# Cross-attention and low-rank FFN on one core: a new order for VectorE and ScalarE, and fills spread over other slots

## Chip, cores, metric

One core of a Trainium2 chip. The metric is the device time of one execution in microseconds, the median of three runs. The engines are called TensorE (PE), VectorE (DVE), ScalarE (ACT), GpSimd (POOL) and SyncE (SP).

## The reference

`x` and `ctx` are [32, 64, 512]. Every batch row goes through a cross-attention with 16 heads, head width 8 and four channels per head, and then through a linear layer with a routed low-rank addend:

```python
x = x + attention(layernorm(x), ctx)
#   q, k, v = x Wq', c Wk', c Wv' + bias; each mixed over the 4 channels:
#   qh = qh + 0.1 * amp * einsum('bhsdi,hij->bhsdj', qh, interference)
#   scores = einsum('bhqdm,bhkdm->bhqkm', qh, kh) / sqrt(8); softmax over the keys
#   out = einsum('bhqkm,bhkdm->bhqdm', softmax, vh) -> Wo' + bo
x = x + ffn(layernorm(x))
#   h @ W' + b + (h @ A[:r]') @ B[:, :r]', with r in (8, 16, 32, 64) picked per token
#   by the largest of four gate scores h @ gate_w' + gate_b
```

## The kernel before

Everything is fp32. A product that has to be exact to fp32 is made of three products of a high part (ScalarE copies it, rounded, out of PSUM) and a low part (VectorE subtracts the high part: `lo_part`, L763).

**Groups and steps.** The 32 batch rows form 8 groups of 4 (256 tokens, two tiles of 128). A group has 8 steps u (a batch row by half of the heads). Group 0 is `ZERO`, groups 1 to 6 are the usual ones (called middle groups here), group 7 is `FINAL`; a prologue (`BEFORE`) prepares the weights and group 0, a tail (`AFTER`) finishes group 7.

**A step on TensorE** (L1219 to L1274), in this order: score product `s_max` for the row maxima; the fills of `slots[0][u]`; `probs_v`, the probabilities of the step before by its values, into `o_ps`; `turn`, a transpose of the maxima `top`; the fills of `slots[1][u]`; the second score product `s_exp`, begun with `shift`, which subtracts the maxima.

**A step on VectorE** (L990 to L1026): `top` (maxima of `s_max`, L995); `turn_lo` (low part of an attention output); `next_x` (Newton steps and normalisation of the next layer norm); its half of the fills of `slots[0][u]`; `shift` from `turn` (L1005, L1009); `out_norm`, the normaliser (reciprocal L927 and product `o_sb` L929); `routing`, some 14 small operations; `norms` (statistics) and its half of the fills of `slots[1][u]`. **On ScalarE** (L654 to L676): seeds of 1/sqrt, high parts of the fills, the exponential `prob` (L668), `turn_out` (high part of `o_sb`, so it waits for `out_norm`), and a share of the masks (L616, L619).

**Fills** are the pieces of the linear work, and the tables of slots say in which step each is done: `c`, `x`, `h` transposes of context, first and second normalised input (tile 0 or 1; `H0` is group 7's own tile 0), `q`, `k`, `v` projections, `o` output projection, `xa` (`X0`) low-rank product and gate scores, `xt` (`T0`) its transpose after the routing, `f0` to `f3` quarters of the last linear layer (each ends with a low-rank addend that needs the low part of `xt`), `Wo`, `Wf` transposes of weights. All go through two PSUM banks in turn, by their position in the order: a fill waits until VectorE or ScalarE has drained the one two places before it (`bank_drained`, L1094).

The order of each engine is written out by hand; there is no planner. SyncE loads `c_in` and `x_in` for two groups ahead (L378 to L385) and stores `y`.

Of the kernel before, what the change touches and what calls it, by code (L numbers as in the profile page):

```python
# [33 lines left out]
P = 128  # L34
# [5 lines left out]
def xattn_ffn(nc, x, ctx, wq, bq, wk, bk, wv, bv, inter, amp, wo, bo, wf, bf, la, lb, gw, gb, out):  # L40
# [28 lines left out]
    ZERO_SLOTS = ((("Wo0", "v0"), ("v1",), ("c0", "c1"), ("k1",), ("q0",), ("q1",), ("Wf0",), ("Wf2",)),  # L69
                  (("Wo1",), ("Wo2", "Wo3"), ("k0",), ("x0", "x1"), ("k2",), ("k3",), ("Wf1",), ("Wf3",)))  # L70
    LAST_SLOTS = ((("o0",), ("v1",), ("h0",), ("h1",), ("xt", "f0"), ("f1",), ("f2",), ("X0",)),
                  (("v0",), ("o1",), (), ("xa",), (), ("O0",), ("H0",), ("f3",)))

# [95 lines left out]
    with ExitStack() as stack:  # L169
# [120 lines left out]
        hi_made = sem("hi_made")  # L290
        bank_drained = [sem(f"bank_drained{i}") for i in range(2)]
# [212 lines left out]
        def _(act):  # L504
# [27 lines left out]
            def hi_part(it, name, dst):  # L532
# [3 lines left out]
                if name[0] in "hH":  # L536
                    j = int(name[1])
                    nc.scalar.activation(hT[:, :, j * P:(j + 1) * P], src, ACT.Copy)
# [100 lines left out]
            def seeds(it, u):  # L639

                g = it.g
                if it is FINAL:
                    if u in (1, 2):
                        seed_rstd(1, g - 1, (u - 1,), u - 1)
                    elif u == 6:
                        seed_rstd(1, g, (0,), 1)
                elif u == 3 and it.post:
# [6 lines left out]
            def iteration(it):  # L654
                g = it.g
                for u in range(UG):
# [15 lines left out]
                    if not first and not last_unit:  # L672
                        pu = (u - 1) % UG
                        turn_out(g * UG + u, pu % 2, pu // 2)
                    if u != 1:
# [12 lines left out]
        def _(dve):  # L688
# [252 lines left out]
            def norms(it, u):  # L941
# [14 lines left out]
                elif it is ZERO and u == 1:  # L956
# [14 lines left out]
            def next_x(it, u):  # L971

                if it is FINAL:
                    if u in (1, 2):
                        ln_rstd(1, it.g - 1, (u - 1,), u - 1)
                        if u == 1:
                            dve.wait_ge(fill_done, it.done(it.names[0]))
                        ln_apply(1, it.g - 1, x1, hn, (u - 1,), u - 1)
# [11 lines left out]
            def iteration(it):  # L990
                g = it.g
                for u in range(UG):
# [5 lines left out]
                    if not (isinstance(g, int) and g == 0 and u < 2):  # L998
                        turn_lo(g * UG + (u - 1), u % 2, (u - 2) % UG // 2)
                    next_x(it, u)  # L1000
                    for name in it.slots[0][u]:
                        do_fill(it, name)
# [8 lines left out]
                    last.then_inc(shift_done, 1)  # L1011
                    if not (isinstance(g, int) and g == 0 and u == 0):
# [3 lines left out]
                    if "X0" in it.slots[0][u]:  # L1016
                        routing(it, "X0")
# [305 lines left out]
```

## Time and profile before

| | |
|---|---|
| median of three runs | 538.14 us (536.99 to 539.67) |
| profiled execution: time, span | 538.49 us, 536.7 us |
| TensorE busy, matmuls | 494.5 us (92%), 7018 |
| VectorE, ScalarE, GpSimd busy | 406.4, 239.1, 143.5 us |
| mean granted clock of TensorE | 0.99 |
| chain that ended last | TensorE 77%, VectorE 17%, ScalarE 3% |

Matmuls are pipelined and overlap, so a busy TensorE isn't TensorE at its peak; what counts here is where it waits and for whom.

### The profile page before, as it was taken

How to read it: one execution, taken by the hardware profiler on the slowest of the kernel's cores; microseconds unless marked ns; L12 is line 12 of the kernel's file. 1: busy time of each engine (PE TensorE's matmuls, PEld its weight loads, DVE VectorE, ACT ScalarE, POOL GpSimd, SP SyncE). 2: the span in 40 equal slices, each digit the busy share in tenths (PEclk: the TensorE clock that was granted, in tenths of full speed). 3: DMA queues.
4: the chain of work that ended last, by engine and by line, in shares of the span. 5: the costliest groups of instructions: out<-in, count | busy, mean ns of one | idle time of the engine just before them, and what ended most of it. 6: DMA issues, size and time to landing. Idle time of an engine off the chain costs nothing.

```text
span 536.7 us, 16028 instructions
## 1 busy us (share of the span) xinstructions
PE 494.5 (92%) x7018; PEld 432.1 (81%) x7018; DVE 406.4 (76%) x946; ACT 239.1 (45%) x515; POOL 143.5 (27%) x126
## 2 busy tenths in 40 slices
PE   4998797999999999999999999999999999967876
PEld 4986686788987889788987988788987998757755
DVE  4668858987788877887788777887788786877753
ACT  1553555446433663356325563266433653343311
POOL 1168204051231504070323303070404223040010
PEclk9999999999999999999999999999999999989997
DMA  7901200020010200020011101020010001000011
GB/s 245 333 4 41 79 2 2 2 80 2 1 42 4 79 1 11 32 81 2 1 42 41 42 2 40 1 81 2 2 42 2 3 1 42 1 1 2 2 40 39
DMA packets 12636, 19.77 MB, mean 37 GB/s; under 512 B 3540, under 2 KB 3540, under 8 KB 12568
## 3 DMA queue, kind: packets, MB, share of 16 engines
q1 hardware_dynamic: 9344, 12.47, 6.9%
q10 hardware_dynamic: 3224, 6.29, 3.4%
q8 instruction: 55, 0.90, 0.7%
q14 instruction: 13, 0.11, 0.1%
HBM read 14.57 MB, written 4.19 MB: 35 GB/s over the span
## 4 chain that ended last, share of the span: by engine, by line
PE 77%; DVE 17%; ACT 3%; issue 1%; DMA 1%; DVEq 0%; ACTq 0%
PE fill L1075 42%; PE s_exp L1270 9%; PE o_ps L1207 5%; PE o_ps L1214 4%; PE s_exp L1267 3%; DVE v_blk L800 3%; PE fill L1167 3%; DVE rden L927 2%; PE s_max L1231 2%; PE turn L1247 2%; DVE top L995 2%; DVE shift L1009 2%; PE s_max L1068 1%; DVE oT_lo L763 1%; DVE actT_lo L763 1%
## 5 line engine op out<-in xcount | busy, mean ns | idle before, releaser
L668 ACT ACTIVATE prob<-s_exp 128x1024 f32<-128x1024 f32 x64 | 65.9, 1030 | 166.5 <-PE s_exp L1270 166.5
L427 POOL TENSOR_TENSOR k_top<-qk,chan_mask 128x1024 fp32r<-128x1024 f32 x31 | 58.7, 1894 | 177.8 <-ACT qk L545 139.4
L995 DVE TENSOR_REDUCE top<-s_max 128x16 f32<-128x1024 f32 x64 | 77.7, 1214 | 17.0 <-PE s_max L1231 16.8
L1270 PE MATMUL s_exp<-qk_masked 64*128 64x128 f32 x1024 | 72.2, 281 | 0.0
L480 POOL TENSOR_TENSOR x_y<-x_y,bf_row 128x512 f32<-128x512 f32 x16 | 20.5, 1282 | 172.2 <-DVE x_y L877 137.1
L1270 PEld LDWEIGHTS s_exp<-qk_masked 64*128 64x128 f32 x1024 | 63.2, 190 | 0.0
L927 DVE RECIPROCAL rden<-o_ps 128x128 f32<-128x128 f32 x64 | 61.3, 958 | 1.9
L616 ACT ACTIVATE qk_masked<-qk,chan_mask 128x256 f32<-128x256 f32 x124 | 55.8, 502 | 0.0
L545 ACT ACTIVATE qk<-fill,bqk 128x256 f32<-128x256 f32 x64 | 28.6, 471 | 59.3 <-PE fill L1075 59.3
L1005 DVE TENSOR_SCALAR shift<-turn 128x128 bf16<-128x128 f32 x64 | 18.4, 288 | 39.9 <-PE turn L1247 39.6
L1207 PE MATMUL o_ps<-prob,ones 128*32 128x128 f32 x1024 | 41.2, 279 | 1.0 <-ACT prob L668 0.9
L1214 PE MATMUL o_ps<-prob,v_blk 128*32 128x64 f32 x2048 | 40.3, 219 | 0.0
L1075 PE MATMUL fill<-cT_hi,wT_k_hi 128*128 128x256 f32 x128 | 38.6, 302 | 1.2 <-DVE cT_lo L763 1.2
L1009 DVE SCALAR_TENSOR_TENSOR shift<-turn,shift 8x128 bf16<-8x128 f32 x128 | 36.5, 285 | 3.1
L1075 PE MATMUL fill<-actT_hi,wT_q_hi 128*128 128x256 f32 x128 | 37.5, 293 | 1.0 <-DVE actT_lo L763 1.0
L1267 PE MATMUL s_exp<-shift,pick 64*128 64x128 bf16 x512 | 25.9, 220 | 12.2 <-DVE shift L1009 11.3
L1214 PEld LDWEIGHTS o_ps<-prob,v_blk 128*32 128x32 f32 x2048 | 36.7, 110 | 0.0
L1075 PE MATMUL fill<-cT_lo,wT_k_hi 128*128 128x256 f32 x128 | 36.0, 281 | 0.0
L1075 PE MATMUL fill<-actT_lo,wT_q_hi 128*128 128x256 f32 x128 | 35.9, 281 | 0.0
L1075 PE MATMUL fill<-cT_hi,wT_k_lo 128*128 128x256 f32 x128 | 35.9, 280 | 0.0
L1075 PE MATMUL fill<-actT_hi,wT_q_lo 128*128 128x256 f32 x128 | 35.9, 280 | 0.0
L1267 PEld LDWEIGHTS s_exp<-shift,pick 64*128 64x128 bf16 x512 | 14.8, 95 | 25.6 <-DVE shift L1009 15.9
(183 smaller groups left out, 1247.5 us busy)
## 6 DMA issues: line engine op xcount, KB each, us to landing
c_in<-in_ctx_dram SPq DMA_DIRECT2D x7, 512.0 KB, 3.6
x_in<-in_x_dram SPq DMA_DIRECT2D x7, 512.0 KB, 3.6
out_dram<-x_y SPq DMA_DIRECT2D x7, 512.0 KB, 2.8
qk<-in_L_xattn_Wk_dram ACTq DMA_DIRECT2D x1, 1024.0 KB, 6.1
qk_masked<-in_L_xattn_Wq_dram ACTq DMA_DIRECT2D x1, 1024.0 KB, 9.9
v_blk<-in_L_xattn_Wv_dram ACTq DMA_DIRECT2D x1, 1024.0 KB, 14.0
hT_xbo<-in_L_xattn_Wo_dram ACTq DMA_DIRECT2D x1, 1024.0 KB, 16.4
x_y<-in_L_ffn_W_dram ACTq DMA_DIRECT2D x1, 1024.0 KB, 19.6
```

Source lines behind the costliest of these rows:

```text
L427: nc.gpsimd.tensor_tensor(k_top[b % 2][:], k_sb[par][:, :, toks].unsqueeze(2).broadcast_to([P, KC, M, S]), chan_mask[:].unsqueeze(1).unsqu ...
L545: last = nc.scalar.activation(dst[:, kb, :], bank[:, kbl * GT:(kbl + 1) * GT], ACT.Identity, bias=bqk[:, w, kb:kb + 1])
L616: return nc.scalar.activation(k_chan[b % 2][:, :, part], k_sb[par][:, :, toks], ACT.Copy, scale=chan_mask[:, part:part + 1])
L668: nc.scalar.activation(prob[:].rearrange("p a b c n -> p (a b c n)"), s_exp[:].rearrange("p a b c n -> p (a b c n)"), ACT.Exp, scale=SCALE)\
L927: nc.vector.reciprocal(rden[:], o_den.rearrange("p (a s) -> p a s", a=2)).then_inc(rden_done, 1)
L995: nc.vector.tensor_reduce(top[:, :, 0:2 * M], s_max[:].rearrange("p r k m s -> p r (k m) s"), AX.X, ALU.max)\
L1009: last = nc.vector.scalar_tensor_tensor(shift[r0 + 32:r0 + 32 + 2 * M, :], turn[r0:r0 + 2 * M, 0:P], -1.0, shift[r0:r0 + 2 * M, :], ALU.mu ...
L1075: last = mm(dst, a(i_), b(j_), start=(c == 0 and n_ == 0), stop=(c == KC - 1 and n_ == 2 and not more))
L1207: mm(o_den[strip, :], ones[:, window], prob[:, r, kbl, mp, :], start=(mp == 0), stop=(mp == 1), skip_group_check=True, tile_position=(0, s ...
L1214: last = mm(o_num[strip, a * S:(a + 1) * S], v_blk[:, b, h, window], prob[:, r, kbl, mp, a * S:(a + 1) * S], start=False, stop=(mp == 1), ...
L1267: mm(s_exp[:, r, kbl, mp, :], pick[rows, n:n + NE], shift[rows, :], start=(kbl == 0 and mp == 0), stop=False, skip_group_check=True)
L1270: last = mm(s_exp[:, r, kbl, mp, :], k_chan[b % 2][rows, kb, 2 * mp:2 * mp + 2].rearrange("p m s -> p (m s)"), q_par[b % 2][rows, kb].rear ...
```

## The change

Three things are moved.

- **Slots.** In group 0 `Wf0` goes from step 6 to step 2, `k0` and `k1` to `k3` go one place later, and `k3` takes the place of `Wf0`. In the last group step 4 gives `xt`, `f0` to step 5, `f0` to `f2` go one step later, and `X0` shares step 7 with `f2`. Two fills are begun ahead of their slots (`LAST_BEGUN`): the first tile of `xa` in step 2, half of the products of `f0` in step 4. In the tail `T0`'s low part comes behind the normaliser.
- **VectorE's order.** `turn_lo` comes behind the shift (except in step 1, and step 5 of the last group). Behind the shift too: `f` fills of the first slot, `v0` in group 0, `h1` in the last group. Fills of `x0`, `x1`, `h0`, `h1`, `H0` in the second slot come straight behind the shift, ahead of `out_norm`. Newton steps and normalisation for group 1 go from step 1 of group 0 to step 2. In the last group those of the second tile go behind the shift, and the routing goes behind the shift of step 4.
- **ScalarE's order.** In the last group the seeds of 1/sqrt are made at the end of a step, behind `turn_out`, ahead of the masks, instead of at the start of the next. A new semaphore `h_made` counts the copies into `hT`, so that `xa` waits for these alone and not for the high part behind them.

```diff
              (("v0",), ("c0", "o1"), ("x1", "k0"), ("k1",), ("h0", "h1"), ("k2",), ("f0", "f1"), ("f3",)))
-    ZERO_SLOTS = ((("Wo0", "v0"), ("v1",), ("c0", "c1"), ("k1",), ("q0",), ("q1",), ("Wf0",), ("Wf2",)),
-                  (("Wo1",), ("Wo2", "Wo3"), ("k0",), ("x0", "x1"), ("k2",), ("k3",), ("Wf1",), ("Wf3",)))
-    LAST_SLOTS = ((("o0",), ("v1",), ("h0",), ("h1",), ("xt", "f0"), ("f1",), ("f2",), ("X0",)),
+    ZERO_SLOTS = ((("Wo0", "v0"), ("v1",), ("c0", "c1"), ("k0",), ("q0",), ("q1",), ("k3",), ("Wf2",)),
+                  (("Wo1",), ("Wo2", "Wo3"), ("Wf0",), ("x0", "x1"), ("k1",), ("k2",), ("Wf1",), ("Wf3",)))
+    LAST_SLOTS = ((("o0",), ("v1",), ("h0",), ("h1",), (), ("xt", "f0"), ("f1",), ("X0", "f2")),
                   (("v0",), ("o1",), (), ("xa",), (), ("O0",), ("H0",), ("f3",)))
+    LAST_BEGUN = {2: ("xa", (0,)), 4: ("f0", (0, 1))}
+    LAST_ROUTED = 4
...
                     j = int(name[1])
-                    nc.scalar.activation(hT[:, :, j * P:(j + 1) * P], src, ACT.Copy)
+                    nc.scalar.activation(hT[:, :, j * P:(j + 1) * P], src, ACT.Copy).then_inc(h_made, 1)
                 nc.scalar.activation(dst, src, ACT.Copy).then_inc(hi_made, 1)
...
                 if it is FINAL:
-                    if u in (1, 2):
-                        seed_rstd(1, g - 1, (u - 1,), u - 1)
-                    elif u == 6:
-                        seed_rstd(1, g, (0,), 1)
-                elif u == 3 and it.post:
+                    return
+                if u == 3 and it.post:
                     seed_rstd(1, g - 1)
...
                         turn_out(g * UG + u, pu % 2, pu // 2)
+                    if it is FINAL and u in (0, 1):
+                        seed_rstd(1, g - 1, (u,), u)
+                    elif it is FINAL and u == 5:
+                        seed_rstd(1, g, (0,), 1)
                     if u != 1:
...
                     ln_stats(0, g + 1, x_sb)
-                elif it is ZERO and u == 1:
+                elif it is ZERO and u == 2:
                     ln_rstd(0, g + 1)
...
                 if it is FINAL:
-                    if u in (1, 2):
-                        ln_rstd(1, it.g - 1, (u - 1,), u - 1)
-                        if u == 1:
-                            dve.wait_ge(fill_done, it.done(it.names[0]))
-                        ln_apply(1, it.g - 1, x1, hn, (u - 1,), u - 1)
+                    if u == 1:
+                        ln_rstd(1, it.g - 1, (0,))
+                        dve.wait_ge(fill_done, it.done(it.names[0]))
+                        ln_apply(1, it.g - 1, x1, hn, (0,))
                     elif u == 6:
...
                         .then_inc(max_done, 1)
-                    if not (isinstance(g, int) and g == 0 and u < 2):
+                    turned = not (isinstance(g, int) and g == 0 and u < 2)
+                    turn_first = u == 1 or it is FINAL and u == 5
+                    if turned and turn_first:
                         turn_lo(g * UG + (u - 1), u % 2, (u - 2) % UG // 2)
                     next_x(it, u)
+                    after_shift = [name for name in it.slots[0][u]
+                                   if name[0] == "f" or it is ZERO and name == "v0" or it is FINAL and name == "h1"]
                     for name in it.slots[0][u]:
-                        do_fill(it, name)
+                        if name not in after_shift:
+                            do_fill(it, name)
...
                     last.then_inc(shift_done, 1)
+                    if it is FINAL and u == 2:
+                        ln_rstd(1, g - 1, (1,), 1)
+                        ln_apply(1, g - 1, x1, hn, (1,), 1)
+                    if it is FINAL and u == LAST_ROUTED:
+                        routing(it)
+                    turns_next = any(name in ("x0", "x1", "h0", "h1", "H0") for name in it.slots[1][u])
+                    if turns_next:
+                        for name in it.slots[1][u]:
+                            do_fill(it, name)
+                    for name in after_shift:
+                        do_fill(it, name)
+                    if turned and not turn_first:
+                        turn_lo(g * UG + (u - 1), u % 2, (u - 2) % UG // 2)
                     if not (isinstance(g, int) and g == 0 and u == 0):
...
                         routing(it)
-                    if "X0" in it.slots[0][u]:
-                        routing(it, "X0")
                     urgent = u in (1, 5) if it is FINAL else any(name[0] in "cxhfW" for name in it.slots[1][u])
...
                         norms(it, u)
-                    for name in it.slots[1][u]:
-                        do_fill(it, name)
-                    if "xa" in it.slots[1][u]:
-                        routing(it)
+                    if not turns_next:
+                        for name in it.slots[1][u]:
+                            do_fill(it, name)
+                    if "X0" in it.slots[0][u]:
+                        routing(it, "X0")
                     if urgent:
...
             turn_lo(NG * UG - 1, 0, BG - 1)
-            do_fill(FINAL, "T0")
             out_norm(NG * UG)
             turn_lo(NG * UG, 1, BG - 1)
+            do_fill(FINAL, "T0")
             for name in AFTER.names:
...
-            def out_products(j, bank):
+            def out_products(j, bank, chunks=range(KC)):
                 tok, cols = slice(j // 2 * P, (j // 2 + 1) * P), slice(j % 2 * (DM // 2), (j % 2 + 1) * (DM // 2))
-                for c in range(KC):
+                for c in chunks:
                     three(bank[:, 0:DM // 2], lambda i_: actT[i_][:, c, tok], lambda j_: wT["f"][j_][:, c, cols], c, more=True)
...
+                if part is None and it is FINAL:
+                    for begun, chunks in LAST_BEGUN.values():
+                        if begun == name:
+                            part = tuple(range(chunks[-1] + 1, TT if name == "xa" else KC))
                 if it.free(name) > 0 and (part is None or part[0] == 0):
...
                 elif name in ("xa", "X0"):
-                    for i in low_rank_tiles(it, name):
-                        made, turned = (it, "H0") if name == "X0" else post_tile(it, "h", i)
-                        pe.wait_ge(hi_made, made.split(turned))
+                    for i in low_rank_tiles(it, name) if part is None else part:
+                        h_group = it.g if name == "X0" else it.g - 1
+                        pe.wait_ge(h_made, h_group * TT + (i + 1))
                         for c in range(KC):
...
                                       start=(c == 0), stop=(c == KC - 1))
+                    if part is not None and part[-1] < TT - 1:
+                        return
                 elif name in ("xt", "T0"):
...
                             pe.wait_ge(bank_drained[made.bank(turned)], made.drained(turned))
-                    out_products(j, bank)
+                    out_products(j, bank, range(KC) if part is None else part)
+                    if part is not None and part[-1] < KC - 1:
+                        return
                     if j == 0:
...
                         do_fill(it, name)
+                    if it is FINAL and u in LAST_BEGUN:
+                        do_fill(it, *LAST_BEGUN[u])
                     pe.wait_ge(shift_done, g * UG + (u + 1))
```

## Rows read from the trace of the kernel before

**Rows 1.** Windows: start:end, length, busy PE, PEld, DVE, ACT, POOL, clock, DMA.

```profile
39.00:97.10 58.10, 48.48 (x749) 41.36 (x749) 43.35 (x87) 28.97 (x60) 21.51 (x16) 1.00 0.09 29
156.10:215.10 59.00, 58.13 (x858) 50.76 (x857) 46.82 (x111) 27.68 (x61) 16.67 (x12) 1.00 0.08 27
451.20:506.00 54.80, 44.93 (x669) 37.24 (x671) 42.43 (x101) 21.34 (x48) 8.39 (x6) 0.97 0.03 12
475.00:479.00 4.00, 3.66 (x40) 3.20 (x44) 2.30 (x4) 1.26 (x3) 0.80 (x1) 0.60 0.02 4
484.20:485.85 1.65, 0.11 (x2) 0.00 (x0) 1.49 (x13) 1.65 (x4) 0.00 (x0) 1.00 0.00 0
```

**Rows 2.** Waits of TensorE: us in total, times, longest us.

```profile
PE s_exp L1267 <- DVE shift L1009: 11.3, 8, 4.3
```

**Rows 3.** Timeline of VectorE in group 0: start, length, operation, idle before.

```profile
47.03 1.29 DVE L695 BATCH_NORM_STATS2 st<-x_in 128x6 f32<-128x512 f32 x2 [0.53 <-DMA x_in<-in_x_dram]
...
48.63 1.19 DVE L995 TENSOR_REDUCE top<-s_max 128x16 f32<-128x1024 f32 x1
50.45 1.73 DVE L800 TENSOR_TENSOR v_blk<-fill,bv_row 64x256 f32<-64x256 f32 x4 [0.63 <-PE fill L1075]
...
55.55 0.15 DVE L708 TENSOR_TENSOR half_vr<-rstd 128x2 f32<-128x2 f32 x1
...
57.33 1.22 DVE L995 TENSOR_REDUCE top<-s_max 128x16 f32<-128x1024 f32 x1
```

**Rows 4.** Timeline of TensorE in group 0.

```profile
60.09 0.36 PE L1075 MATMUL fill<-cT_hi,wT_k_hi 128*128 128x256 f32 x1 [1.16 <-DVE cT_lo L763]
...
61.67 0.40 PE L1267 MATMUL s_exp<-shift,pick 64*128 64x128 bf16 x8
...
67.14 0.40 PE L1267 MATMUL s_exp<-shift,pick 64*128 64x128 bf16 x8
...
69.74 0.36 PE L1075 MATMUL fill<-actT_hi,wT_q_hi 128*128 128x256 f32 x1 [1.01 <-DVE actT_lo L763]
...
93.77 0.40 PE L1267 MATMUL s_exp<-shift,pick 64*128 64x128 bf16 x8 [0.92 <-DVE shift L1009]
```

**Rows 5.** Groups of VectorE instructions by shape, middle groups: busy us, mean ns.

```profile
L927 DVE RECIPROCAL rden<-o_ps 128x128 f32<-128x128 f32 x48 | 46.0, 958 | 1.5
...
L763 DVE TENSOR_TENSOR actT_lo<-fill,actT_hi 128x512 fp32r<-128x512 f32 x24 | 15.8, 679 | 0.0
```

**Rows 6.** Timeline of TensorE in a middle group (156 to 215).

```profile
175.26 0.66 PE L1135 MATMUL fill<-ident,xn 128*128 128x128 f32 x4 [0.31 <-DVE cT_lo L763]
...
193.52 2.00 PE L1167 MATMUL fill<-agT,hT_xbo 128*128 128x68 f32 x16 [0.33 <-DVE actT_lo L763]
```

**Rows 7.** Timeline of ScalarE: same middle group, and the last group.

```profile
192.53 0.62 ACT L539 ACTIVATE actT_hi<-fill 128x512 fp32r<-128x512 f32 x1
...
478.86 1.30 ACT L616 ACTIVATE qk_masked<-qk,chan_mask 128x256 f32<-128x256 f32 x3
```

**Rows 8.** Timeline of TensorE in the last group.

```profile
475.27 0.61 PE L1267 MATMUL s_exp<-shift,pick 64*128 64x128 bf16 x8 [4.35 <-DVE shift L1009]
...
486.06 0.41 PE L1172 MATMUL fill<-ident,hT_xbo 128*128 128x128 f32 x2 [1.75 <-DVE hT_xbo L828]
...
490.43 0.40 PE L1267 MATMUL s_exp<-shift,pick 64*128 64x128 bf16 x8 [1.01 <-DVE shift L1009]
...
510.22 0.40 PE L1267 MATMUL s_exp<-shift,pick 64*128 64x128 bf16 x8
```

**Rows 9.** Timeline of TensorE in the tail.

```profile
513.03 0.47 PE L1075 MATMUL fill<-wT_o_hi,oT_hi 128*128 128x512 f32 x1 [1.47 <-DVE oT_lo L763]
...
518.50 0.50 PE L1075 MATMUL fill<-wT_o_hi,oT_hi 128*128 128x512 f32 x1 [1.15 <-DVE oT_lo L763]
...
525.97 1.95 PE L1167 MATMUL fill<-agT,hT_xbo 128*128 128x68 f32 x8 [1.27 <-ACT actT_hi L539]
```

**Rows 10.** Timeline of VectorE in the tail.

```profile
516.30 0.29 DVE L763 TENSOR_TENSOR xaT_lo<-fill,xaT_hi 128x128 fp32r<-128x128 f32 x1 [3.41 <-ACT xaT_hi L569]
```

More of the change, by code:

```diff
@@ L290, in xattn_ffn @@
         hi_made = sem("hi_made")
+        h_made = sem("h_made")
         bank_drained = [sem(f"bank_drained{i}") for i in range(2)]
```

## The prediction

> **What bounds the kernel now.** I read the busy time by stage first, then what TensorE waited for, then the timelines of the stages with waits. By stage [rows 1]: in one of the six middle groups TensorE is busy 58.13 of 59.00 us, so an order can win at most 0.87 us there. In group 0 it is busy 48.48 of 58.10, in the last group 44.93 of 54.80: almost 10 us of idle time each. The waits name the main cause [rows 2]: the second score product stands 11.3 us, in 8 places, behind `shift` of VectorE. So VectorE's order, not its amount of work (43.35 of 58.10 us in group 0), sets these two stages, and the tail behind the last step is a chain of single waits [rows 9, 10].
>
> I work out the new start of the same instruction step by step (step u of a group is one pass of the unit loop); the difference to its old start is the gain so far. Work that only moves within TensorE keeps its old length.
>
> **Group 0, part by part.** In step 0 the eviction of `v0` goes behind the shift. That frees TensorE early, but the gain is lost again: VectorE then waits for the DMA of `x_in`, which ends at 47.03 as before, and the maximum of step 1 still starts at 48.63 [rows 3]. What lies ahead of that DMA (the SyncE queue, GpSimd's residual add) isn't touched. In step 1 `v1`'s product is earlier, so its eviction of 1.73 us follows the maximum at 49.8 instead of 50.45 [rows 3]: gain 0.65.
>
> Step 2: Newton steps and normalisation stood between 55.55 and 57.33, 1.78 us ahead of the maximum [rows 3]; they go to the end of step 2. The maximum starts at 57.33 - 0.65 - 1.78 = 54.9. It ends at 56.0, the low parts of `c0` and `c1` follow without `turn_lo`, each about 0.6 (one is 0.68 long, they overlap a little [rows 5]), and the shift of 0.9 ends at 58.1. `k0`, which waited 1.16 us and started at 60.09 [rows 4], isn't there any more: four transposes of `Wf0` fill the place, in the shadow of the low parts. With `k0` the second scores began at 61.67 [rows 4]; now at 58.1: gain 3.5.
>
> Step 3 gives some of it back. VectorE now has behind the shift `turn_lo` (0.2), the reciprocal of 0.96 us [rows 5] with its product (1.25 in all), the low part of `Wf0` (0.6) and the moved 1.78: its maximum starts at 61.85, TensorE's `turn` waits for it until 63.1, and behind it `x0`, `x1`, the shift and the second scores start at 64.45 instead of 67.14 [rows 4]: gain 2.7. `k0` lies in this step ahead of `turn` and is what TensorE does meanwhile.
>
> Step 4: the low parts of `x0` and `x1` go ahead of the normaliser, so `q0` no longer waits 1.01 us at 69.74 [rows 4]; its bound is TensorE's own scores at 65.55 plus 0.4: 65.95, gain 3.8. Steps 4 and 5 are TensorE's own work, before and after.
>
> Steps 6 and 7: before, each held two transposed weights, with little for TensorE to do, and their low parts ahead of the shift. Now `k3` replaces `Wf0`, and the old `turn_lo` (0.8 and more with its wait for ScalarE) is behind the shift. Second scores of step 6: 84.4, gain 4.2. In step 7 one weight's low part is still ahead of the shift, but is ready when `turn` is: 89.2 instead of 93.77 [rows 4]. **Group 0: -4.6 us.** The mapped keys are evicted later by one step; GpSimd's masking for group 1 then ends about 6 us before it is read, so the move costs nothing. `x_in` for group 2 is loaded behind the later normalisation, but is read 25 us after.
>
> **Middle groups.** Only the order matters here. Two waits stand in each, six times over: `x1`'s transposes 0.31 us behind the low part of `c1`, and the low-rank product 0.33 behind the low part of `h0` [rows 6]. Without `turn_lo` (which waits for ScalarE) ahead, the low part of `c1` starts as soon as its high part is there: 0.3 us. At `h0` I take almost nothing: its low part is earlier, but `h1`'s high part ends on ScalarE only at 192.53 + 0.62 = 193.15 [rows 7], its low part runs to 193.8, then come `turn_lo` and 1.25 us of normaliser; the next probabilities-by-values product waits for that until 195.3, against 195.45 before; the maximum behind it ends at 196.4, and `turn` starts within 0.05 us of its old time. Sum 0.36 x 6: **-2.2 us**; bounds 0 and 0.87 x 6 = 5.2.
>
> **Last group.** Step 2: the second tile's Newton steps and normalisation go behind the shift, and ScalarE's seed comes ahead of its masks. `shift` then waits for the low part of `h0` alone, from 471.4; the second scores start at 472.6 instead of 475.27, with the first low-rank tile in the gap: 2.6. The old wait of 4.35 us [rows 8] was followed by 4.00 us at a granted clock of 0.60 [rows 1]: at most 1.6 us were lost to it (4.00 x 0.40), of which I take 1.0, as the products of steps 2 and 3 fill only part of it. Without a long wait I let the clock stay at 2.4 GHz. Gain 3.6.
>
> Step 3: `h1`'s low part is behind the shift, but the second low-rank tile needs ScalarE's copy of `h1`, behind 1.3 us of masks [rows 7]: second scores 478.2, gain 4.5. Step 4: the wait of 1.75 us for the routing at `xt` [rows 8] goes, as does half of `f0`; second scores at 483.05 instead of 490.43 [rows 8]: gain 7.4, most of it work put off. Step 5 gets it back with a new wait. Routing (1.65 us [rows 1]) now runs behind step 4's shift, and the normaliser behind it ends at 486.1. ScalarE waits for that in `turn_out`, then makes 1.2 us of masks and only then `xt`'s high part; VectorE's low part ends at 488.3. TensorE, through with `f0`'s products at 485.85, stands some 2.5 us ahead of the low-rank addend, and everything behind it (`turn`, `O0`) waits too. Gain after step 5: 5.2. Step 6 loses part of the old wait for `H0`: 6.3. Step 7 takes `f2` in: its second scores start at 505.9 instead of 510.22 [rows 8]: gain 4.3.
>
> **Tail.** The first half of `o1` waited 1.47 us for `turn_lo` [rows 9]; it still does, as routing of `X0` (about 1.5) is ahead: 509.2, gain 3.8. Then the normaliser no longer stands behind `T0`'s low part at 516.30, which idled 3.41 us first [rows 10]: TensorE's wait of 1.15 us at 518.50 [rows 9] falls to 0.4: gain 4.6. Last, the low-rank product at 525.97 waited 1.27 us for ScalarE's second copy of `h1` [rows 9] and now waits for the first one alone: 0.5. **Last group and tail: -5.1 us.**
>
> **Sum.** 4.6 + 2.2 + 5.1 = 11.9; the profiled execution took 538.49 us (span 536.7 and 1.8 around it), so 526.6. The median of the runs is 538.14, within their spread.
>
> At the clock a row and a rule can be set side by side. The stretch behind the wait of 4.35 us shows 0.60, some of it at 1.2 and some at 2.4 GHz, while group 0 with all its waits kept 1.00 [rows 1, 8]. The Trainium skill, TensorE: Matmul & The Clock Gate, section HAM oscillation, says that a kernel whose bursts are parted by waits falls back to the half clock and pays at every burst; this trace agrees for the one long wait. By it the new wait of step 5 would cost up to 1.6 us more, 528.2; that is half of the first rival.
>
> **Rivals.**
> First, the clock falls in step 5 or at the wait of 1.9 us ahead of `o1`, and the middle groups give nothing. The new 2.5 us lies between waits that did nothing and the one that did. Price: 4.00 x (1 - 0.60) = 1.6 us at most for each fall, 2.2 for the middle groups: 529 to 532.
>
> Second, more is gained: all 0.87 us of the middle groups (-3.0) or the wait of step 5 mostly hidden (-2): 521.5 to 524.5. Against it: `turn` of step 5 in the middle groups is held by the maximum.
>
> Third, the edit only moves the waits: each stage's gain is eaten by VectorE in the next, as step 3 of group 0 eats 0.8. For that about 9 of 11.9 us must go: 535.5 to 541. Against it: VectorE has 12 us of idle time in each middle group [rows 1].
>
> Fourth, slower: low parts of `h0` and `h1` ahead of the normaliser make VectorE the bound in step 5 of all six middle groups. In the working above `h1`'s high part at 193.15 [rows 7] just costs TensorE the 0.4 us that `h0` gives it; beyond that each microsecond of lateness costs six. To end above 541.2 it must eat 11.9 us and 2.7 more, 14.6 over six groups: 2.4 us in each, on top of the 0.4. `h1`'s high part stands ahead of the exponential in ScalarE's order, and the change puts nothing ahead of it, so I see no source for that much.
>
> **How the numbers follow.** Forecast, 524.5 to 529: 0.60. First rival, with slips of the same size in the last group, 529 to 535.4: 0.21. Second: 0.10. Third: 0.05, of which nearly all within 0.5% (2.7 us, about what a measurement can tell here). Fourth: 0.04. Faster 0.91, same 0.05, slower 0.04. The range leaves out the third and fourth (0.09) and the ends of the first two: 522 to 532.
>
> **What would show it.** In group 0 the score product of group 1 starts near 90.3 instead of 94.87; the waits on `shift` sum to about 2.5 us instead of 11.3; no Newton step ahead of a maximum in step 2. Middle groups last 58.6 us. The last group has no wait of 4 us and no clock of 0.60 near its step 2, and shows one new wait of about 2.5 us on `xaT_lo`. The prediction is wrong if step 5 of the middle groups shows a wait for `o_sb`, or if the clock falls in more places than before.

## The result and the profile after

The median fell from 538.60 us (536.99 to 539.67, five runs) to 534.41 (532.29 to 535.42): ratio 0.9919, 95% interval 0.9896 to 0.9942, or 0.8% faster. A second set of runs gave 533.17 against 537.51, 0.9906 (0.9877 to 0.9935). The direction was forecast, the amount wasn't: 4.2 us instead of 11.9, and 534.41 lies above the range.

The profiled execution of the kernel after has a span of 533.3 us, 3.4 less than before (it took 535.08 us, 0.7 above the median). By stage, from the first score product of a group to that of the next:

| stage | before | after | difference | predicted |
|---|---|---|---|---|
| group 0 | 55.86 | 56.82 | +0.96 | -4.6 |
| six middle groups | 355.80 | 354.24 | -1.56 | -2.2 |
| last group and tail | 86.03 | 83.43 | -2.60 | -5.1 |

Windows over these stages, columns as in [rows 1]. The windows of [rows 1] are cut at other places: a middle group of the kernel before is 59.3 us long, not 59.0. The kernel before, group 0 and group 2:

```profile
39.01:94.87 55.86, 46.24 (x737) 39.58 (x738) 41.26 (x82) 27.03 (x55) 21.50 (x16) 1.00 0.09 30
154.18:213.47 59.29, 58.42 (x864) 50.96 (x862) 47.11 (x111) 27.98 (x61) 16.67 (x12) 1.00 0.08 29
```

The kernel after, group 0, group 2, the last group as far as its last second scores, the tail:

```profile
38.81:95.63 56.82, 48.88 (x737) 42.10 (x738) 42.28 (x81) 27.20 (x55) 21.42 (x16) 0.94 0.10 29
155.14:214.07 58.93, 58.41 (x864) 50.96 (x862) 46.83 (x111) 28.00 (x61) 16.67 (x12) 1.00 0.09 29
449.87:506.97 57.10, 50.07 (x752) 41.45 (x749) 43.40 (x110) 22.93 (x50) 8.29 (x6) 0.97 0.03 11
506.97:533.30 26.33, 18.44 (x155) 16.47 (x154) 11.56 (x48) 3.67 (x9) 2.55 (x2) 0.79 0.11 40
```

The column to look at is the clock. Group 0 kept 1.00 before and has 0.94 now. Its TensorE is busy 48.88 us for the same 737 matmuls that took 46.24 before, so 2.6 us of "busy" are slower products, not more of them. The waits of TensorE after (us in total, times, longest):

```profile
PE s_exp L1297 <- DVE shift L1017: 3.6, 7, 0.8
PE turn L1275 <- DVE top L998: 3.5, 2, 3.1
...
PE fill L1107 <- DVE xaT_lo L767: 2.6, 1, 2.6
PE o_ps L1235 <- DVE o_sb L933: 2.2, 7, 0.6
...
PE fill L1095 <- DVE oT_lo L767: 2.0, 1, 2.0
```

The 11.3 us on `shift` [rows 2] are down to 3.6, as meant. In their place stand a wait of 3.06 us for `top` in step 3 of group 0, which was forecast to end at 63.1 and ends at 65.25, one of 2.58 for `xaT_lo`, forecast at 2.5, and 2.00 for `oT_lo` in the tail (1.47 before). What VectorE did ahead of the first of them shows beside GpSimd's rows; this is the kernel after, steps 2 and 3 of group 0.

```profile
59.47 0.68 DVE L767 TENSOR_TENSOR wT_f_lo<-fill,wT_f_hi 128x512 fp32r<-128x512 f32 x1
59.65 1.90 POOL L430 TENSOR_TENSOR k_top<-qk,chan_mask 128x1024 fp32r<-128x1024 f32 x1 [7.24 <-PE s_max L1259]
60.07 1.48 DVE L712 TENSOR_TENSOR half_vr<-rstd 128x2 f32<-128x2 f32 x1
61.50 1.04 POOL L435 TENSOR_TENSOR q_top<-qk,par_mask 128x512 fp32r<-128x512 f32 x1
61.59 0.96 DVE L714 SCALAR_TENSOR_TENSOR half_vr<-mv,half_vr 128x2 f32<-128x2 f32 x1
62.59 0.17 DVE L716 TENSOR_SCALAR half_vr<-half_vr 128x2 f32<-128x2 f32 x1
...
63.98 1.22 DVE L998 TENSOR_REDUCE top<-s_max 128x16 f32<-128x1024 f32 x1
```

Two instructions of the Newton step on two columns, which usually take 0.15 ([rows 3]) and 0.16 us, take 1.48 and 0.96. They end at 61.55 and 62.55, and GpSimd's two masking products end at 61.55 and 62.54. The low part of `Wf0`, which reads PSUM, ran through the start of the masking at its usual 0.68. And TensorE behind it, same kernel, three places:

```profile
65.25 0.47 PE L1275 MATMUL turn<-ident,top 128*128 128x128 f32 x1 [3.06 <-DVE top L998]
65.52 1.91 PE L1159 MATMUL fill<-ident,xn 128*128 128x128 f32 x8
...
487.81 0.58 PE L1107 MATMUL fill<-b_parts,xaT_hi 128*128 128x256 f32 x1 [2.58 <-DVE xaT_lo L767]
...
488.54 1.08 PE L1235 MATMUL o_ps<-prob,ones 128*32 128x128 f32 x16
...
510.32 0.47 PE L1095 MATMUL fill<-wT_o_hi,oT_hi 128*128 128x512 f32 x1 [2.00 <-DVE oT_lo L767]
...
511.95 1.08 PE L1235 MATMUL o_ps<-prob,ones 128*32 128x128 f32 x16
...
523.02 1.95 PE L1191 MATMUL fill<-agT,hT_xbo 128*128 128x68 f32 x8 [0.78 <-ACT hT_xbo L541]
```

Eight transposes take 1.91 us where 1.04 is usual, the sixteen products into `o_ps` 1.08 instead of 0.64: behind all three waits the clock was at 1.2 GHz for a time. The last row is one gain that came as forecast: the wait of 1.27 us [rows 9] is 0.78.

**Theory A**, formed from these rows: the missing time is, first, VectorE standing still while GpSimd masks, and second, what TensorE's clock loses behind the waits. **Rivals:** B, step 3 of group 0 has too much VectorE work whatever GpSimd does; C, moving the masking only moves the stall; and that only the waits count and the clock doesn't.

### The profile page after: what moved, and what is told of

Read it like the earlier page. It is cut to its first block, busy times and chain, and to the rows that moved or that the text cites. A ratio compares the mean times of both kernels' runs of the same rounds, so it can differ in the third digit from the quotient of the medians.

```text
span 533.3 us, 16029 instructions
## 1 busy us (share of the span) xinstructions
PE 498.2 (93%) x7018; PEld 435.3 (82%) x7018; DVE 401.9 (75%) x946; ACT 239.4 (45%) x515; POOL 143.3 (27%) x126
## 4 chain that ended last, share of the span: by engine, by line
PE 76%; DVE 13%; ACT 5%; DMA 2%; issue 1%; POOL 1%; DVEq 0%; ACTq 0%; SPq 0%
PE fill L1095 40%; PE s_exp L1300 9%; PE o_ps L1235 6%; PE o_ps L1242 4%; PE s_exp L1297 3%; PE turn L1275 3%; DVE v_blk L804 2%; DVE rden L931 2%; PE s_max L1259 2%; PE fill L1159 2%; ACT hT_xbo L541 2%; ACT actT_hi L542 1%; PE s_max L1088 1%; PE fill L1107 1%; DVE actT_lo L767 1%
## 5 line engine op out<-in xcount | busy, mean ns | idle before, releaser
L1242 PE MATMUL o_ps<-prob,v_blk 128*32 128x64 f32 x2048 | 41.4, 222 | 0.0
L1235 PEld LDWEIGHTS o_ps<-prob,ones 128*32 128x32 f32 x1024 | 24.7, 110 | 16.8 <-issue 9.6
L1242 PEld LDWEIGHTS o_ps<-prob,v_blk 128*32 128x32 f32 x2048 | 37.9, 112 | 0.1
L1095 PE MATMUL fill<-wT_f_hi,actT_hi 128*128 128x256 f32 x112 | 33.4, 299 | 0.0
```

The source lines that it names most:

```text
L1095: last = mm(dst, a(i_), b(j_), start=(c == 0 and n_ == 0), stop=(c == KC - 1 and n_ == 2 and not more))
L1235: mm(o_den[strip, :], ones[:, window], prob[:, r, kbl, mp, :], start=(mp == 0), stop=(mp == 1), skip_group_check=True, tile_position=(0, s ...
L1242: last = mm(o_num[strip, a * S:(a + 1) * S], v_blk[:, b, h, window], prob[:, r, kbl, mp, a * S:(a + 1) * S], start=False, stop=(mp == 1), ...
```

## Experiments

Medians against the kernel before on the same chip; group 0, step 5 (second scores of step 4 of the last group to those of step 5) and the stretch from the last group to the end come from each profiled execution. Each run has four to six executions and one profile.

| run | median us (range) | ratio (interval) | group 0 | step 5 | last group, tail |
|---|---|---|---|---|---|
| before | 537.51 to 538.60 | 1 | 55.86 | 7.45 | 86.03 |
| after | 534.41 (532.29 to 535.42) | 0.9919 (0.9896 to 0.9942) | 56.82 | 11.52 | 83.43 |
| after, again | 533.17 (529.66 to 534.82) | 0.9906 (0.9877 to 0.9935) | 55.89 | 11.45 | 83.43 |
| masking later | 528.17 (527.11 to 528.43) | 0.9798 (0.9770 to 0.9826) | 52.32 | 11.56 | 81.41 |
| xt early | 529.68 (527.50 to 530.04) | 0.9818 (0.9790 to 0.9847) | 54.14 | 8.10 | 79.42 |
| turn first | 530.88 (527.19 to 532.46) | 0.9843 (0.9807 to 0.9880) | 56.85 | 11.52 | 80.20 |
| all three | 523.70 (522.26 to 524.74) | 0.9712 (0.9682 to 0.9743) | 52.10 | 8.09 | 77.77 |
| busy wait | 530.62 (528.62 to 533.10) | 0.9865 (0.9838 to 0.9892) | 54.49 | 10.02 | 79.84 |
| norm undone | 529.88 (529.55 to 530.27) | 0.9848 (0.9826 to 0.9870) | 52.96 | 11.55 | 81.47 |
| all three, busy tail | 522.84 (522.21 to 523.40) | 0.9718 (0.9696 to 0.9740) | 52.16 | 8.09 | 75.72 |

**Masking later.** One constant in GpSimd's program:

```diff
-                        pool.wait_ge(scores_done, g * UG + 2 * (b - 1))
+                        pool.wait_ge(scores_done, g * UG + (6 if it is ZERO and b == 3 else 2 * (b - 1)))
```

> The kernel after, with one constant changed: in group 0 GpSimd's masking for tile 3 (the high parts of keys and queries) waits for six finished score products instead of four, so that it no longer lies in the stretch in which VectorE makes the moved Newton steps. No work is removed. Theory A (VectorE's instructions with two inputs in SBUF stand still until GpSimd's masking instruction ends; TensorE's idle time behind that takes its clock down): the two stretched Newton steps (1.48 and 0.96 us in the kernel after) take 0.15 to 0.2 us each, the maximum of step 3 starts 2.3 us earlier, TensorE's wait of 3.06 us ahead of it falls under 1 us, the products behind it run at 2.4 GHz (x8 transposes 1.0 us instead of 1.9), and the kernel takes 528 to 531 us, 3 to 5 less than after. Rival B (the moved normaliser, low part and Newton steps are simply too much for VectorE in step 3, whatever GpSimd does): the wait stays near 3 us, and the time stays at 534. Rival C (the stall goes, but the new place of the masking stretches something that is just as dear): the stretched instructions appear two steps later, 532 to 534.

Same instructions on VectorE, other times; this run, VectorE and then TensorE:

```profile
60.02 0.15 DVE L712 TENSOR_TENSOR half_vr<-rstd 128x2 f32<-128x2 f32 x1
...
60.20 0.16 DVE L714 SCALAR_TENSOR_TENSOR half_vr<-mv,half_vr 128x2 f32<-128x2 f32 x1
...
61.78 1.22 DVE L998 TENSOR_REDUCE top<-s_max 128x16 f32<-128x1024 f32 x1
...
63.06 0.33 PE L1275 MATMUL turn<-ident,top 128*128 128x128 f32 x1 [0.92 <-DVE top L998]
...
63.22 1.04 PE L1159 MATMUL fill<-ident,xn 128*128 128x128 f32 x8
...
64.39 0.40 PE L1297 MATMUL s_exp<-shift,pick 64*128 64x128 bf16 x8
```

The Newton steps are short, the wait is 0.92, and the second scores of step 3 start 25.87 us after the group's first score product (64.39 - 38.52), where the prediction had 25.44 (64.45 - 39.01); without the edit it was 28.55 (67.36 - 38.81). Rivals B and C fall: 528.17, at the lower end of what theory A gave. Not all of that gain lies where the edit is. Against the trace of after, group 0 is 4.5 us shorter, and the last group with the tail, which the edit doesn't touch, 2.0: in this trace the clock stayed up behind the wait of 2.00 us for `oT_lo`, which is there as in after.

**Xt early.** In the last group, ScalarE makes the high part of `xt` behind the exponential of step 4 (its `do_fill` of step 5 is left out in turn), VectorE the low part at the end of that step; these two lines stand in the programs of both:

```diff
+                    if it is FINAL and u == 4:
+                        do_fill(it, "xt")
```

> The kernel after, with the high and the low part of xt in the last group made one step earlier: ScalarE makes the high part right behind the exponential of step 4, ahead of the normaliser's copy and its masks, VectorE the low part at the end of step 4. Nothing is removed. If TensorE's wait of 2.58 us for that low part and the fall of its clock behind it are both paid for: the wait falls under 0.7, the products behind it take 0.6 instead of 1.08 us, the second scores of step 5 start 3 to 4 us earlier, and the kernel takes 530 to 531.5. If only the wait counts: 532.4. Rival (the wait only moves to the next maximum, as VectorE then holds step 5): no change, 534.

Step 5 went from 11.52 to 8.10 us. TensorE in this run, at the wait of group 0 and at that for the low part:

```profile
64.34 0.33 PE L1280 MATMUL turn<-ident,top 128*128 128x128 f32 x1 [3.06 <-DVE top L1001]
64.51 1.04 PE L1164 MATMUL fill<-ident,xn 128*128 128x128 f32 x8
...
482.29 0.39 PE L1112 MATMUL fill<-b_parts,xaT_hi 128*128 128x256 f32 x1 [0.65 <-DVE xaT_lo L770]
```

The first two rows are a gift: nothing was changed in group 0, the wait of 3.06 us is there to the hundredth, but in this execution the clock didn't fall behind it, and group 0 lasted 54.14 us instead of 56.82. So that fall is worth 2.7 us, and it doesn't come every time. The median, 529.68, is somewhat below the range for wait and clock, 530 to 531.5.

**Turn first.** The routing of `X0` in step 7 goes behind the last `turn_lo`:

```diff
-                    if "X0" in it.slots[0][u]:
-                        routing(it, "X0")
...
             turn_lo(NG * UG - 1, 0, BG - 1)
+            routing(FINAL, "X0")
```

> The kernel after, with the routing of X0 in the tail moved behind the last step's turn_lo on VectorE. Nothing is removed. If TensorE's wait of 2.00 us ahead of the first half of o1 and the fall of its clock behind it are both paid for: the wait falls to about 0.6, the products behind it take 0.6 instead of 1.08 us, and the kernel takes 532 to 533 (1.4 to 2.3 us less). Rival (the tail is then held by the routing itself, as the x addend needs it): the wait appears in front of the next product, and the time stays at 534.

```profile
509.21 0.47 PE L1094 MATMUL fill<-wT_o_hi,oT_hi 128*128 128x512 f32 x1 [0.67 <-DVE oT_lo L767]
...
510.78 0.64 PE L1234 MATMUL o_ps<-prob,ones 128*32 128x128 f32 x16
```

The wait is 0.67 instead of 2.00 and the products behind it run at 2.4 GHz. The median is 530.88, lower than the 532 to 533 expected, but the runs spread over 5 us, as falls elsewhere come and go. In the trace the tail lasts 23.11 us where it was 26.33; 1.33 of that is the wait, and the clock was higher over the whole tail (0.93 against 0.79), at places that the edit doesn't touch too. So the size of this one gain is known only to a microsecond or so.

**All three.**

> The kernel after, with the three edits of the runs before together: GpSimd's third masking of group 0 two steps later, xt of the last group one step earlier, the routing of X0 behind the last turn_lo. If the three lie in different stretches and each pays as theory A says, the gains add: 4 + 3 + 1.8 = 9 us, 524 to 527. If the clock counts for nothing, 2.3 + 1.9 + 1.4 = 5.6 us at most: 528.5. If the waits only move on: 534.

523.70, just under the expected 524 to 527; as 528.5 was the best that the waits alone could give, the clock's share is in it. Stage by stage the gains come back: 52.10 for group 0, 8.09 for step 5, and 24.12 for the tail. The medians of the three single runs don't add up: their ratios lie 0.012, 0.010 and 0.008 below after's, 0.030 in all, and this one 0.021, as single runs also gained where their edits don't reach. Group 0 and the last group as far as its last second scores have a granted clock of 1.00 here; only the tail has 0.83.

**After, again,** on one chip with the next three:

> The kernel after, unchanged, beside the next three on one chip. Three traces so far hold TensorE's wait of 3.06 us in step 3 of group 0 (after, xt early, turn first); behind it the clock fell in two of them and in one it did not, and group 0 lasted 56.8, 56.9 and 54.1 us. If that fall comes in some executions only, the times lie in two heaps about 2.7 us apart, 531 to 532.5 and 534 to 535.5, and the median in either. If not, they lie within 1 us of 534.

The six times, 529.66 to 534.82, do not form two heaps: there are several places where the clock may fall, and in this trace it fell in group 0 later than in the first (55.89 us, between 54.14 and 56.82).

**Busy wait.** The stall stays, TensorE is given something to do in it:

```diff
+                    if it is ZERO and u == 3:
+                        for _ in range(22):
+                            tr(turn[:, P:2 * P], ident[:], ident[:])
                     pe.wait_ge(max_done, g * UG + (u + 1))
```

> The kernel after, with 22 transposes of the identity into an unused part of a bank put on TensorE in step 3 of group 0, ahead of its wait for the maximum. They take about 0.12 us each, 2.6 of the 3.06 us of the wait, and no other work changes: the stall by GpSimd stays, only TensorE is not idle in it. If the clock falls because of the idle time: the stretched Newton steps are still there, group 0 lasts 54.1 us as in the trace without the fall, and the times lie in the lower heap, 530.5 to 532. If the clock does not follow the idle time: group 0 lasts 56.8 in some executions still, median as after's. If the transposes themselves get in the way: later than after's lower heap by what they stick out.

```profile
61.86 2.62 PE L1276 MATMUL turn<-ident 128*128 128x128 f32 x22
...
64.99 0.33 PE L1278 MATMUL turn<-ident,top 128*128 128x128 f32 x1 [0.50 <-DVE top L998]
65.15 1.04 PE L1159 MATMUL fill<-ident,xn 128*128 128x128 f32 x8
```

The Newton steps took 1.48 and 0.96 here too, `top` was as late, yet group 0 lasted 54.49 us, 1.4 to 2.4 less than in the traces in which its clock fell, and the median is 2.55 below after's on the same chip. That the transposes kept the clock up isn't shown by this one trace, as xt early kept it in the same wait without them. The times were hardly closer together than after's (4.5 us from lowest to highest against 5.2). Step 5 shows why: its wait of 2.58 is untouched, but it lasted 10.02 us, not 11.5, as the clock stayed up in this execution. So of the 3.4 us that the earlier `xt` gained there, 1.9 were the wait (10.02 - 8.10) and 1.5 the clock.

**Norm undone.** One part of the change taken back:

```diff
-                elif it is ZERO and u == 2:
+                elif it is ZERO and u == 1:
                     ln_rstd(0, g + 1)
```

> The kernel after, with one part of the change undone: the Newton steps and the normalisation of group 1's x go back to the end of step 1 of group 0, ahead of the maximum of step 2. Theory A (they are dear only where they meet GpSimd's masking): they take 0.2 us each again; step 2 is 1.8 us later, its second scores at about 59.8; step 3 has no wait of 3 us, and from there TensorE needs 5.5 us to the next second scores (6.47 less a wait of 0.92 in the run with the later masking), which start at 65.3. So group 0 lasts about 53.2 us, 0.9 more than with the later masking and 0.9 to 3.6 less than in the kernel after; the kernel takes 529 to 531. Rival (VectorE is simply full there, the work is late wherever it stands): group 0 lasts 55 us or more, and the time is that of after, 532 to 535.

Group 0 lasted 52.96, forecast 53.2, and the kernel took 529.88 against 533.17 for after on the same chip. That move alone, made to gain time, cost 3.3 us as it stood by the medians and 2.9 in group 0 of the traces (55.89 - 52.96), and against the same move with the masking out of the way (52.32) undoing it loses 0.6.

**All three, busy tail.**

```diff
+            for _ in range(14):
+                tr(turn[:, P:2 * P], ident[:], ident[:])
             do_fill(AFTER, "h1")
+            for _ in range(5):
+                tr(turn[:, P:2 * P], ident[:], ident[:])
             do_fill(AFTER, "xa")
```

> The run with all three edits, and 14 and 5 transposes of the identity on TensorE in the tail, ahead of the last transposed tile and ahead of the low-rank product, where it waits 2.04 and 0.78 us. In the three-edit run's trace the granted clock of the last stretches is 0.62, 0.50 and 0.74 with TensorE busy 1.88, 3.00 and 3.00 of 3 us: up to 1.88 x 0.38 + 3.0 x 0.50 + 3.0 x 0.26 = 3.0 us. If idle time takes the clock down: the last products take 0.28 us instead of 0.41 throughout, 520.5 to 522 in all. If the fall comes from something else: no change, 523.7.

The tail's clock is 1.00 in the trace, against 0.83 with all three edits alone, and it is 22.06 us long against 24.12. In ten traces TensorE stands idle for 2.03 or 2.04 us ahead of that last transposed tile, and the clock fell behind it in all ten; here TensorE is busy there and it didn't. The mean clock of whole executions says the same: 1.000 in all five here, in one of six with the three edits alone. The median, 522.84, misses the expected range by 0.8. Against before its ratio, 0.9718, is that of all three, 0.9712, within the intervals: the two are the fastest versions and not told apart.

**Ports alone.** A series of five forms, first with GpSimd idle, then while it masks (one execution, 565.64 us):

> The disputed cost by itself: behind the last output of the kernel after, VectorE runs five forms of instruction on 128 x 32 floats, three of each, first with GpSimd idle and then while GpSimd repeats its masking product (1.9 us each, 16 in a row); the results go nowhere. The span is longer by the added work, some 35 us, and says nothing of the kernel. The forms: a subtraction of an SBUF tile from a PSUM tile, a multiply-add with constants on one SBUF tile, a copy of one SBUF tile, a subtraction of two SBUF tiles, an add-then-multiply of two SBUF tiles. With GpSimd idle each takes 0.1 to 0.2 us. Theory A (two inputs in SBUF stand still until GpSimd's instruction ends): the last two forms take up to 1.9 us each and end together with a masking product; the PSUM form, the one-input multiply-add and the copy keep their times, the copy perhaps not. Rival D (any VectorE instruction on SBUF is slowed by GpSimd's traffic): the multiply-add and the copy are stretched as well. Rival E (the Newton steps were slow for another reason, such as their semaphores): no form changes by more than 0.1 us.

VectorE's groups by line (busy us, mean ns of one), first the series with GpSimd idle, then with GpSimd masking:

```profile
L1097 DVE SCALAR_TENSOR_TENSOR xn<-x_in 128x32 f32<-128x32 f32 x3 | 0.4, 192 | 0.0
L1093 DVE TENSOR_TENSOR xn<-x_in 128x32 f32<-128x32 f32 x3 | 0.4, 191 | 0.0
L1081 DVE TENSOR_TENSOR xn<-turn,x_in 128x32 f32<-128x32 f32 x3 | 0.4, 180 | 0.0
L1089 DVE COPY xn<-x_in 128x32 f32<-128x32 f32 x3 | 0.3, 180 | 0.0
L1085 DVE TENSOR_SCALAR xn<-x_in 128x32 f32<-128x32 f32 x3 | 0.3, 176 | 0.0
...
L1093 DVE TENSOR_TENSOR xn<-x_in 128x32 f32<-128x32 f32 x3 | 2.1, 752 | 1.9 <-POOL k_top L432 1.9
L1097 DVE SCALAR_TENSOR_TENSOR xn<-x_in 128x32 f32<-128x32 f32 x3 | 2.1, 751 | 7.8 <-POOL k_top L432 7.8
L1085 DVE TENSOR_SCALAR xn<-x_in 128x32 f32<-128x32 f32 x3 | 2.1, 743 | 3.6 <-POOL k_top L432 3.6
L1089 DVE COPY xn<-x_in 128x32 f32<-128x32 f32 x3 | 2.1, 743 | 1.9 <-POOL k_top L432 1.9
L1081 DVE TENSOR_TENSOR xn<-turn,x_in 128x32 f32<-128x32 f32 x3 | 0.4, 185 | 2.0 <-POOL k_top L432 2.0
```

The one that was held, of the three multiply-adds:

```profile
537.85 1.89 POOL L432 TENSOR_TENSOR k_top<-qk,chan_mask 128x1024 fp32r<-128x1024 f32 x1
537.90 1.88 DVE L1085 TENSOR_SCALAR xn<-x_in 128x32 f32<-128x32 f32 x1
```

Of three instructions of such a form, the first started 0.05 us ahead of a masking product and took its usual 0.18 or 0.19, the second started 0.05 or 0.06 behind its start and took 1.88, and the third ran at 0.17 or 0.18 as the product ended. Theory A held for the two-input forms and was too narrow: the one-input multiply-add and the copy stand still as well, as rival D said. Only the form with an input in PSUM goes through at 0.18. Rival E falls. The Trainium skill, SBUF — State Buffer, section Who interferes with whom, gives this as a lock: VectorE with two SBUF inputs, or in one of its faster modes that use both ports (copy and multiply-add can), and a GpSimd instruction that reads SBUF shut each other out for a whole instruction. These runs agree, 1.88 us for a 0.18 us instruction.

## Why the prediction was wrong

**Group 0, steps 0 to 2: right.** The second scores of step 2 were forecast at 58.1, which is 19.1 us after the group's first score product (39.01), and started 19.2 after it (57.98 - 38.81).

**Group 0, step 3: the step that failed.** It costed the moved Newton steps and normalisation at "the moved 1.78", taken from where they stood before [rows 3], and asked only what lay ahead of them on VectorE. In their new place GpSimd masks, and there they took 3.91 (60.07 to 63.98): the two stretched instructions lasted 2.13 us more than their usual 0.31. So `top` started at 63.98, 25.2 us after the group's first score product, where 61.85 was forecast, 22.8 after it; with the masking elsewhere (run masking later) it was 23.3, and the second scores of the same step came out 0.4 us from the forecast, so the rest of the working held. Of the 5.6 us by which group 0 missed, 1.8 are this stall (54.14 - 52.32), 2.7 the clock behind it (56.82 - 54.14), and of the rest of 1.1 some 0.4 stood at step 3 and 0.6 came in step 7.

The trace of before had shown it. I put the slow `turn_lo` down to its "wait for ScalarE"; these are VectorE and GpSimd of the kernel before:

```profile
63.33 1.90 POOL L427 TENSOR_TENSOR k_top<-qk,chan_mask 128x1024 fp32r<-128x1024 f32 x1 [10.79 <-PE s_max L1231]
64.43 0.95 DVE L763 TENSOR_TENSOR oT_lo<-o_sb,oT_hi 128x128 fp32r<-128x128 f32 x1
...
469.68 1.90 POOL L427 TENSOR_TENSOR k_top<-qk,chan_mask 128x1024 fp32r<-128x1024 f32 x1
470.45 1.27 DVE L763 TENSOR_TENSOR oT_lo<-o_sb,oT_hi 128x128 fp32r<-128x128 f32 x1
471.54 1.09 POOL L432 TENSOR_TENSOR q_top<-qk,par_mask 128x512 fp32r<-128x512 f32 x1
471.65 0.99 DVE L708 TENSOR_TENSOR half_vr<-rstd 128x1 f32<-128x1 f32 x1
```

A subtraction that takes 0.29 elsewhere lasts 0.95 and 1.27 while GpSimd masks. A wait would stand in the idle time ahead of an instruction; here the instruction itself is long, which is the sign. It also means that up to 1.8 of the 4.35 us of [rows 8] were GpSimd's, not VectorE's order.

**Group 0, step 7: "the move costs nothing" was wrong.** I asked whether the masking for group 1 ends in time, not what it shuts out meanwhile. It ran from 87.97 and `turn_lo` beside it took 0.89; everything behind it on VectorE, `top` of step 7 included, came 0.6 us later, and step 7 was about half a microsecond longer than forecast. This is read from the trace; no run tested it.

**Middle groups: right in five, missed in one, -1.56 for -2.2.** Both waits of [rows 6] are gone, and TensorE waits 0.28 us for `o_sb` in step 5. The working had that wait ("waits for that until 195.3", against the 0.4 us gained at `h0`), though the list of signs names it as a refutation; the two don't fit each other. Five of the six groups last 58.93 to 58.95 us where all six were 59.30 before: the 0.36 that was forecast. (The forecast 58.6 is too short because the window of [rows 1] is.) What is missing lies in the first of them, group 1, which lasts 59.51, and 59.48 to 59.51 in each trace with the new order. In its step 1 TensorE waits 0.67 us for `v_blk`:

```profile
110.08 0.51 PE L1095 MATMUL fill<-wT_o_hi,oT_hi 128*128 128x512 f32 x1 [0.67 <-DVE v_blk L804]
...
196.05 0.64 PE L1235 MATMUL o_ps<-prob,ones 128*32 128x128 f32 x16 [0.28 <-DVE o_sb L933]
```

In step 0 of group 1 `turn_lo`, now behind the shift and ahead of the evictions of `v`, took 0.67 us beside an addition of GpSimd, and the first eviction starts 0.7 us later than before, counted from the group's first score product. That this is the cause is read from the trace and not tested.

**Last group, steps 2 to 4: right.** Counted from the group's first score product, the second scores of the three steps start 2.7, 4.4 and 7.3 us earlier than before; forecast were 2.7, 4.5 and 7.4.

**Last group, step 5, and the tail: the wait right, the clock wrong.** The new wait was forecast at 2.5 and is 2.58. But "without a long wait I let the clock stay at 2.4 GHz" failed: behind it the clock fell in six of the seven traces that hold it, 1.5 us. By the rule of the Trainium skill that the prediction set beside [rows 1, 8] (TensorE: Matmul & The Clock Gate, section HAM oscillation), a kernel whose bursts are parted by waits pays at every burst. These seven traces agree but for one. In the tail the clock fell behind the wait of 2.00 us too, and the tail gained 0.15 us where 0.8 was forecast. The first rival had this, but not group 0, and so its price was short as well, 529 to 532. Its wider range, 529 to 535.4, holds the result by luck: it was left for slips in the last group, and the largest slip was in group 0.

The second sign that the prediction named against itself came as well: after its first rise the granted clock is at 1.2 GHz in five stretches of this trace, in three of the trace before.

The third rival, that the edit only moves the waits, came nearest for group 0 alone, by another mechanism than its own.

## What to carry to other kernels

Before moving VectorE's work, look at what GpSimd does at the new place: an instruction that reads only SBUF can be held for a whole GpSimd instruction, while one that reads PSUM goes through. An instruction far above its usual length points to such a lock, a gap ahead of it to a wait; take durations from quiet rows and then look at who runs beside the new place. Price a new TensorE wait of the size met here (2.00 to 3.06 us) twice, once for the wait and once for the clock behind it, and treat the second as a cost that may or may not come; where it came here it was about as large as the first. Transposes that compute nothing, put into the gap, kept the clock up in all five executions of the tail; there the gain of 2 us is one trace's, and the medians don't tell it apart.

## What the runs showed of the hardware

- The same wait of TensorE doesn't always take its clock down. That of 3.06 us in group 0 is in five traces with TensorE idle: in one the clock stayed at 2.4 GHz and group 0 lasted 54.14 us, in four it fell to 1.2 GHz, at different points behind the wait's start (55.89, 56.77, 56.82 and 56.85 us). Behind that of 2.58 us it fell in six traces of seven, behind that of 2.00 in four of seven, behind that of 2.03 or 2.04 in the tail in ten of ten. The kernel before kept it in group 0 behind one of 2.22. What decides isn't shown. With all three edits, where the longest wait of group 0 and of the last group up to its last second scores is 1.0 us, it stayed at 2.4 GHz through both.
- With GpSimd masking back to back, an instruction of VectorE that reads only SBUF and started 0.05 or 0.06 us behind a product's start was held until 0.04 or 0.05 us behind its end (1.88 us); one that started 0.05 ahead of it ran at its usual 0.18 or 0.19. GpSimd lost next to nothing: its products took 1.89 or 1.90 us each, sixteen of them 31.46 us in all.
